# Post-LayerNorm attention and FFN kernel: the transposes of the normalised activations go from f32 to bf16, with casts on VectorE

## The chip, the cores and the metric

The kernel runs on the 8 NeuronCores of one Trainium2 chip, two dies of four. Each core computes one of the 8 sequences of the batch and none waits for another. The metric is the device time of the slowest core, in microseconds (us).

## The reference

Per core, x is 2048 x 1024 f32. The computation is one attention layer and one linear layer, each with a residual sum and a LayerNorm:

```python
q, k, v = x @ w_q.T + b_q, x @ w_k.T + b_k, x @ w_v.T + b_v      # 129, 129 and 1024 wide
k_full, v_full = concat([k_0, k]), concat([v_0, v])              # one sink row ahead
out = softmax(q @ k_full.T) @ v_full
x1 = layernorm(x + (x + out))
W_eff = W + up_aux @ (lora_up @ (lora_down @ down_aux))
y = layernorm(x1 + (x1 @ W_eff.T + b))
```

## The kernel before

Every engine's instructions are written out by hand in one program each, and the engines wait for each other through counting semaphores: `t` counts what TensorE has finished, `v` VectorE, `sc` ScalarE, `dx[0]` and `dx[1]` the DMAs into and out of two 128 x 1024 f32 buffers `xs`. The helper names (`TC`, `VC_Y`, `T_TP`, `V_WEFF`, `SC_TP`, ...) give the value that a semaphore has once a certain step is done, so an order of steps on an engine and the table of its counts belong together: `_TORDER` (line 56) for TensorE and `_SORDER` (line 91) for ScalarE; for VectorE the counts are formulas (lines 44 to 46, 54, 55 and 83 to 88).

The stages, in order of time:

1. Projections Q, K and V, row maxima of the scores, and the exponentials of the transposed scores (lines 297 to 397). In the prologue SP loads the bias `bvbs`, `bcols` and the f32 identity `idf`; VectorE and ScalarE wait for the three (`DSY_PRO`).
2. Attention output, 16 tiles j of 128 rows (lines 401 to 424): per tile 17 x (128x1, 128x512, 128x512) matmuls. VectorE follows tile by tile: `p6a_head` (the reciprocal of the row sum, line 575, count `VC_RL`), then `p6a_ln` (residual sum, lines 582 to 585, statistics, and the normalised tile `X1f`, line 598, counts `VC_Y` and `VC_R1`).
3. The transition, where the change lies. TensorE's order is tp0, tp1, A, tp2, B, tp3, then ct(c) and tp(c+4) in turn for c = 0 to 7, then tp12, tp13, ffn0, tp14, ffn1, tp15, ffn2 to ffn15. Here tp(j) (lines 451 to 466) transposes the eight 128 x 128 f32 blocks of tile j of `X1f` into PSUM: the block is the stationary operand and the f32 identity moves; ScalarE (lines 677 to 690) copies the result as bf16 into `X1T`. Even tiles use the PSUM tile `pv1`, odd ones the two halves of `pv0`. A and B (lines 426 to 439) are the small products of the low-rank weights, ct(c) (lines 441 to 449) is the block c of their last product, and VectorE adds it to a 128 x 1024 block of W into bf16 `WeffT` (line 617, here called wf(c)). W's blocks come through `xs` by DMA from SP (lines 271 to 279): the load of block c waits for wf(c-2), which frees its buffer; blocks 0 and 1 wait for tiles 14 and 15 to have read their x (`VC_Y`). In turn ct(c) waits for wf(c-2), for its PSUM half. VectorE's order is: rl15, clearing of `Bb` (line 606), copy of A (608), copy of B (611), the LayerNorm of tile 15 (582 to 598), wf0 to wf7, then z0 to z15.
4. The FFN: ffn(j) (lines 468 to 488) is 18 matmuls of 128x512 on transposed tile j; it waits for ScalarE's copy of tp(j), and for wf7 (j < 2) or z(j-2). VectorE does z(j) (lines 495 to 528: sum and statistics), ScalarE the second LayerNorm's output, SP the store.

Of the kernel before, what the change touches and what calls it, by code (L numbers as in the profile page):

```python
# [22 lines left out]
DG_E2SPLIT = 16 * 13  # L23
DSY_PRO = 48
# [58 lines left out]
_V_Z = [0] * NT  # L83
_V_R2 = [0] * NT
_cnt = V0D + 10
for _j in range(NT):
    _cnt += 1; _V_Z[_j] = _cnt
    _cnt += 1; _V_R2[_j] = _cnt
# [17 lines left out]
_cnt = SC0C  # L106
# [19 lines left out]
def build_nc(debug=False):  # L126
    nc = bass.Bass("TRN2", target_bir_lowering=False)
# [25 lines left out]
    es = contextlib.ExitStack()  # L153
    sb = lambda name, shape, dt: es.enter_context(nc.sbuf_tensor(name, shape, dt))

    with es:
# [3 lines left out]
        Ke2 = sb("Ke2", [128, S], BF16)  # L160
# [11 lines left out]
        idf = sb("idf", [128, 128], F32)  # L172
        X1f = sb("X1f", [128, NT * D], F32)
# [50 lines left out]
        onesS = Qe2[:, 0:2048]  # L224

        with nc.Block() as blk:
# [69 lines left out]
            def _(te):  # L296
# [154 lines left out]
                def emit_tp(j):  # L451
                    te.wait_ge(v, VC_R1(j))
                    if j == 1:
                        te.wait_ge(v, VC_RL(NT - 1))
                    if j >= 2:
                        te.wait_ge(sc, SC_TP(j - 2))
                    for b in range(ND):
                        if j % 2 == 0:
                            outp = TP0[:, b * 128:(b + 1) * 128]
                        else:  # L460
                            outp = PL[b // 4][:, (b % 4) * 128:(b % 4 + 1) * 128]
                        te.matmul(outp,  # L462
                                  X1f[:, j * D + b * 128: j * D + (b + 1) * 128],
                                  idf[:, :], is_transpose=True,
                                  start=(b % 4 == 0), stop=(b % 4 == 3))
                    te.drain(fusable=True).then_inc(t, 1)
# [64 lines left out]
            def _(ve):  # L531
# [70 lines left out]
                for j in range(NT - 1):  # L602
                    p6a_head(j)
                    p6a_ln(j)
                p6a_head(NT - 1)
                ve.memset(Bb, 0.0)
                ve.wait_ge(t, T_A)
                ve.tensor_copy(Ab, FO[0][0:4, :])
                ve.drain().then_inc(v, 1)
                ve.wait_ge(t, T_B)  # L610
                ve.tensor_copy(Bb[0:50, :], FO[0][0:50, :])
                ve.drain().then_inc(v, 1)
                p6a_ln(NT - 1)
                for c in range(ND):
# [167 lines left out]
```

## Time and profile before

| what | us |
|---|---|
| median of 2 runs | 452.18 (451.15 and 453.2) |
| the profiled execution, its own time | 453.57 |
| span of its slowest core (core 6), first to last instruction | 451.8 |
| TensorE / VectorE / ScalarE busy on core 6 | 374.3 / 195.4 / 106.2 |
| transition and FFN on core 6, from the first transpose to the end | 334.2 to 451.8 |

How to read it: rows of a timeline or of stretches are in us from the start of the core's span. PE is TensorE's matmuls, PEld its loads of the stationary operand, DVE VectorE, ACT ScalarE; an engine's name with q is its sequencer. PEclk is the granted TensorE clock: 1.00 is 2.4 GHz, 0.50 is 1.2 GHz. A bracket at the end of a timeline row is the idle time of the engine before it and what ended it.

### The profile page before, as it was taken

To read this page: it belongs to the slowest core of one execution; us is meant where nothing else is said; L and a number is where in the kernel's file an instruction comes from. 1 tells how busy PE (TensorE), PEld (TensorE's weight loads), DVE (VectorE), ACT (ScalarE), POOL (GpSimd) and SP (SyncE) were. 2 spreads that over 40 slices of the span, in tenths; PEclk is the share of its full clock that TensorE was granted. 3 is DMA by queue.
4 is the path that set the end of the run, shared out by engine and by line. 5 is a ranking of instruction groups with operands and counts; after the bars stand their busy time and mean duration, and the time that the engine had idled before them with its cause. 6 is when DMAs were issued, how large, how long until landed. Compare 5 with 4: busy or idle time off the path is not lost.

```text
span 451.8 us, 5136 instructions; the slowest of 8 cores (442.7 to 451.8 us)
## 1 busy us (share of the span) xinstructions
PE 374.3 (83%) x1857; PEld 163.9 (36%) x1893; DVE 195.4 (43%) x322; ACT 106.2 (24%) x127; POOL 18.2 (4%) x38
## 2 busy tenths in 40 slices
PE   0675999999978758889999999999986788998983
PEld 0121333333423213334444444444443444333331
DVE  7000033333399920002445455355356325576764
ACT  0202200000000029881221121111233242333342
POOL 8400000000000000010000000000000000000000
PEclk9968899999899969999999999999999579999998
DMA  7999200000000020005211212112112611222323
GB/s 121 168 163 166 40 0 0 1 0 1 0 1 1 0 94 0 1 2 118 93 48 49 93 48 70 71 49 86 54 46 65 199 64 46 95 116 118 134 99 141
DMA packets 10872, 30.06 MB, mean 67 GB/s; under 512 B 1760, under 2 KB 2912, under 8 KB 10848
## 3 DMA queue, kind: packets, MB, share of 16 engines
q1 hardware_dynamic: 6400, 21.57, 13.6%
q0 software_dynamic: 4448, 8.16, 11.3%
q8 instruction: 16, 0.26, 0.2%
q14 instruction: 8, 0.07, 0.0%
HBM read 28.95 MB, written 8.39 MB: 83 GB/s over the span
## 4 chain that ended last, share of the span: by engine, by line
issue 39%; PEld 28%; DVE 10%; PEldq 8%; DMA 8%; ACT 2%; POOL 2%; DVEq 1%; ACTq 0%; SPq 0%; POOLq 0%
DMA AR<-xT 6%; PEld pv L421 6%; PEld pq L422 6%; PEld pv L335 5%; PEld pq L479 4%; DVE mcols L551 3%; DVE modd L554 2%; PEld pv L462 2%; PEldq L397 2%; DMA xs<-WT 2%; PEldq L488 2%; PEld pq L423 1%; DVE modd L555 1%; POOL AR L230 1%; DVE Vh L617 1%
## 5 line engine op out<-in xcount | busy, mean ns | idle before, releaser
L423 PE MATMUL pq<-Vh,AR 128*128 128x512 bf16 x255 | 96.8, 380 | 1.2
L422 PE MATMUL pq<-Vh,AR 128*128 128x512 bf16 x241 | 90.8, 377 | 0.0
L479 PE MATMUL pq<-Vh,AR 128*128 128x512 bf16 x251 | 60.0, 379 | 6.6 <-issue 5.7
L335 PE MATMUL pv<-AR 128*128 128x512 bf16 x250 | 57.5, 379 | 4.3 <-issue 4.0
L544 DVE TENSOR_TENSOR Vh<-pv,X1f 128x1024 bf16<-128x1024 f32 x16 | 19.6, 1226 | 85.8 <-PEq L339 85.8
L421 PE MATMUL pv<-Vh,AR 128*128 128x1 bf16 x256 | 42.0, 164 | 6.3 <-DVEq L576 4.8
L421 PEld LDWEIGHTS pv<-Vh,AR 128*128 128x128 bf16 x256 | 25.0, 98 | 42.5 <-issue 13.7
L479 PEld LDWEIGHTS pq<-Vh,AR 128*128 128x128 bf16 x256 | 23.8, 97 | 39.7 <-issue 13.5
L335 PEld LDWEIGHTS pv<-AR 128*128 128x128 bf16 x256 | 23.9, 97 | 37.9 <-issue 11.4
L422 PEld LDWEIGHTS pq<-Vh,AR 128*128 128x128 bf16 x256 | 24.5, 96 | 29.0
L575 DVE RECIPROCAL smalls<-pv 128x1 f32<-128x1 f32 x16 | 2.7, 168 | 73.2 <-PEq L424 73.2
L670 ACT ACTIVATE o1s<-pq,smalls 128x1024 f32<-128x1024 f32 x16 | 17.8, 1114 | 59.6 <-DVEq L576 59.6
L303 PE MATMUL pq<-AR 128*128 128x512 bf16 x31 | 11.0, 476 | 21.6 <-DMA AR<-xT 21.5
L645 ACT ACT_TABLE_LOAD x1 | 1.3, 1283 | 105.2 <-DVEq L568 105.2
L462 PE MATMUL pv<-idf,X1f 128*128 128x128 f32 x128 | 21.2, 320 | 5.4 <-issue 3.0
L423 PEld LDWEIGHTS pq<-Vh,AR 128*128 128x128 bf16 x256 | 24.5, 96 | 0.0
L462 PEld LDWEIGHTS pv<-idf,X1f 128*128 128x128 f32 x128 | 17.0, 164 | 14.1 <-issue 14.1
L707 ACT ACTIVATE o1s<-xs,smalls 128x1024 f32<-128x1024 f32 x15 | 18.6, 1241 | 11.3 <-DVEq L528 11.3
L582 DVE SCALAR_TENSOR_TENSOR ys<-xs,o1s 128x512 f32<-128x512 f32 x16 | 11.1, 692 | 21.7 <-ACT o1s L670 21.5
L551 DVE TENSOR_REDUCE mcols<-pq 128x1 f32<-128x2048 f32 x8 | 18.3, 2282 | 2.8 <-PEq L365 2.8
L512 DVE TENSOR_TENSOR xs<-X1f,pq 128x512 f32<-128x512 f32 x15 | 10.3, 688 | 17.2 <-PEq L488 17.2
L675 ACT ACTIVATE smalls<-mvp,smalls 128x1 f32<-128x1 f32 x16 | 4.7, 294 | 48.1 <-DVEq L591 48.1
(126 smaller groups left out, 432.1 us busy)
## 6 DMA issues: line engine op xcount, KB each, us to landing
xs<-x SPq DMA_DIRECT2D x16, 512.0 KB, 3.3
out<-o1s SPq DMA_DIRECT2D x15, 512.0 KB, 2.7
xs<-WT SPq DMA_DIRECT2D x8, 512.0 KB, 4.0
AR<-xT POOLq DMA_DIRECT2D x7, 512.0 KB, 20.3
AR<-wvT POOLq DMA_DIRECT2D x8, 256.0 KB, 31.1
AR<-wqkT POOLq DMA_DIRECT2D x8, 64.5 KB, 15.1
X1f<-bvb SPq DMA_DIRECT2D x1, 512.0 KB, 3.3
AR<-xT POOLq DMA_DIRECT2D x2, 256.0 KB, 8.9
```

Source lines behind the costliest of these rows:

```text
L303: te.matmul(pq[:, n0:n1], wqkb[:, c * 258: c * 258 + 128], XT[:, c * S + n0: c * S + n1], start=(c == 0), stop=(c == ND - 1))
L335: ins = te.matmul(pv[tt % 2][:, n0:n1], XT[:, c * S + tt * 128: c * S + (tt + 1) * 128], wvb[:, c * D + n0: c * D + n1], start=(c == 0), s ...
L421: te.matmul(PL[j % 2][:, 0:1], lhs, r3_, start=first, stop=last)
L422: te.matmul(PO[j % 2][:, 0:512], lhs, r1_, start=first, stop=last)
L423: te.matmul(PO[j % 2][:, 512:1024], lhs, r2_, start=first, stop=last)
L462: te.matmul(outp, X1f[:, j * D + b * 128: j * D + (b + 1) * 128], idf[:, :], is_transpose=True, start=(b % 4 == 0), stop=(b % 4 == 3))
L479: te.matmul(FO[j % 2][:, n0:n1], X1T[:, c * S + j * 128: c * S + (j + 1) * 128], WeffT[:, c * D + n0: c * D + n1], start=(c == 0), stop=False)
L544: ve.tensor_tensor(Vh[:, tt * VW: tt * VW + D], pv[tt % 2][:, :], bvbs[:, :], OP.add).then_inc(v, 1)
L551: ve.reduce_max(mcols[:, j:j + 1], pq[:, :], axis=AX).then_inc(v, 1)
L582: ve.scalar_tensor_tensor(ys[p][:, 0:512], xs[p][:, 0:512], 2.0, o1s[p][:, 0:512], OP.mult, OP.add)
L670: s.activation(o1s[p][:, :], PO[p][:, :], AF.Identity, scale=rls[p]).then_inc(sc, 1)
L707: s.activation(o1s[p][:, :], xs[p][:, :], AF.Identity, bias=nmrp[p], scale=r1p[p]).then_inc(sc, 1)
```

## The change

Each tile of `X1f` is first copied on VectorE into one of four bf16 buffers `X1B`, and tp(j) transposes that copy with a bf16 identity into bf16 PSUM tiles of their own. The buffers lie over `Ke2` (tiles 0 and 1 mod 4) and `PTsink` (2 and 3 mod 4); the PSUM tiles `ptb0` and `ptb1` lie over `pv1`. VectorE's order gets a table `_VORDER`, in which xb(j) is the copy of tile j. ScalarE copies each transposed tile with one instruction for both parities. SP loads the bf16 identity in the prologue, and `DSY_PRO` grows by that DMA.

```diff
-DSY_PRO = 48
+DSY_PRO = 64
+_VORDER = []
+for _j in range(NT - 1):
+    _VORDER += [("rl", _j), ("y", _j), ("r1", _j)]
+    if _j <= 1:
+        _VORDER.append(("xb", _j))
+_VORDER += [("rl", NT - 1), ("xb", 2), ("xb", 3), ("va", 0), ("vb", 0),
+            ("xb", 4), ("xb", 5), ("y", NT - 1), ("r1", NT - 1)]
+for _c in range(ND):
+    _VORDER += [("xb", 6 + _c), ("wf", _c)]
+_VORDER += [("xb", 14), ("xb", 15)]
+for _j in range(NT):
+    _VORDER += [("z", _j), ("r2", _j)]
...
+        idb = sb("idb", [128, 128], BF16)
...
+        ptb = [es.enter_context(nc.psum_tensor(f"ptb{i}", [128, 1024], BF16))
+               for i in range(2)]
...
+        X1B = [Ke2[:, 0:1024], Ke2[:, 1024:2048],
+               PTsink[:, 0:1024], PTsink[:, 1024:2048]]
...
+                sy.dma_start(idb[:, :], idb_d[:, :]).then_inc(dsy, 16)
...
                 def emit_tp(j):
-                    te.wait_ge(v, VC_R1(j))
-                    if j == 1:
-                        te.wait_ge(v, VC_RL(NT - 1))
+                    te.wait_ge(v, V_XB(j))
                     if j >= 2:
                         te.wait_ge(sc, SC_TP(j - 2))
                     for b in range(ND):
-                        if j % 2 == 0:
-                            outp = TP0[:, b * 128:(b + 1) * 128]
-                        else:
-                            outp = PL[b // 4][:, (b % 4) * 128:(b % 4 + 1) * 128]
-                        te.matmul(outp,
-                                  X1f[:, j * D + b * 128: j * D + (b + 1) * 128],
-                                  idf[:, :], is_transpose=True,
-                                  start=(b % 4 == 0), stop=(b % 4 == 3))
+                        te.matmul(ptb[j % 2][:, b * 128:(b + 1) * 128],
+                                  X1B[j % 4][:, b * 128:(b + 1) * 128],
+                                  idb[:, :], is_transpose=True,
+                                  start=True, stop=True)
...
+                def v_xb(j):
+                    if j >= 4:
+                        ve.wait_ge(t, T_TP(j - 4))
+                    ve.tensor_copy(X1B[j % 4],
+                                   X1f[:, j * D:(j + 1) * D]).then_inc(v, 1)
...
                 def s_tp(j):
                     s.wait_ge(t, T_TP(j))
-                    if j % 2 == 0:
-                        s.activation(
-                            bass.AP(PT, j * 128, [[NT * S, 128], [S, ND], [1, 128]]),
-                            TP0[:, :], AF.Copy).then_inc(sc, 1)
-                    else:
-                        s.activation(
-                            bass.AP(PT, j * 128, [[NT * S, 128], [S, 4], [1, 128]]),
-                            PL[0][:, :], AF.Copy)
-                        s.activation(
-                            bass.AP(PT, 4 * S + j * 128,
-                                    [[NT * S, 128], [S, 4], [1, 128]]),
-                            PL[1][:, :], AF.Copy).then_inc(sc, 1)
+                    s.activation(
+                        bass.AP(PT, j * 128, [[NT * S, 128], [S, ND], [1, 128]]),
+                        ptb[j % 2][:, :], AF.Copy).then_inc(sc, 1)
```

## Rows read from the trace of the kernel before

**Rows 1.** Span and mean granted clock of two of the cores.
```profile
core 5: 446.5 us, clock 0.972
core 6: 451.8 us, clock 0.951
```

**Rows 2.** Busy time of core 6 by stretch: us, PE, PEld, DVE, ACT, POOL, PEclk, DMA, GB/s.
```profile
334.20:346.50 12.30, 8.54 (x55) 5.64 (x56) 7.42 (x12) 6.97 (x11) 0.00 (x0) 1.00 0.08 25
346.50:366.20 19.70, 14.73 (x51) 8.41 (x52) 8.59 (x8) 5.78 (x9) 0.00 (x0) 0.57 0.58 172
...
374.90:435.50 60.60, 54.58 (x246) 23.81 (x252) 41.31 (x92) 21.27 (x29) 0.00 (x0) 1.00 0.26 105
```

**Rows 3.** Waits of core 6 from 325 us: total us, times, longest.
```profile
DVE xs L512 <- PEq L488: 17.2, 15, 7.4
```

**Rows 4.** Timeline of core 6, TensorE: start, us, line, tiles [idle before].
```profile
344.77 1.06 PE L462 MATMUL pv<-idf,X1f 128*128 128x128 f32 x8 [0.34 <-DVEq L591]
347.96 0.59 PE L446 MATMUL pq<-QmT,Vh 128*128 128x512 bf16 x2 [2.12 <-DVEq L619]
...
359.19 1.94 PE L462 MATMUL pv<-idf,X1f 128*128 128x128 f32 x8 [0.34 <-DVEq L619]
...
370.63 1.89 PE L479 MATMUL pq<-Vh,AR 128*128 128x512 bf16 x7 [0.44 <-issue]
```

**Rows 5.** Timeline of core 6, VectorE.
```profile
331.39 0.81 DVE L598 TENSOR_SCALAR X1f<-ys,smalls 128x1024 f32<-128x1024 f32 x1
334.13 0.17 DVE L575 RECIPROCAL smalls<-pv 128x1 f32<-128x1 f32 x1 [1.93 <-PEq L424]
334.66 0.91 DVE L606 MEMSET Vh<- 128x1024 bf16 x1 [0.36 <-issue]
337.80 1.21 DVE L608 CAST Vh<-pq 4x1024 bf16<-4x1024 f32 x1 [2.23 <-PEq L432]
340.01 1.22 DVE L611 CAST Vh<-pq 50x1024 bf16<-50x1024 f32 x1 [1.01 <-PEq L439]
341.49 0.69 DVE L582 SCALAR_TENSOR_TENSOR ys<-xs,o1s 128x512 f32<-128x512 f32 x1 [0.26 <-issue]
...
346.56 1.23 DVE L617 TENSOR_TENSOR Vh<-pq,xs 128x1024 bf16<-128x1024 f32 x1 [0.26 <-issue]
348.04 1.23 DVE L617 TENSOR_TENSOR Vh<-pq,xs 128x1024 bf16<-128x1024 f32 x1 [0.26 <-DMA xs<-WT]
...
366.18 1.22 DVE L617 TENSOR_TENSOR Vh<-pq,xs 128x1024 bf16<-128x1024 f32 x1 [1.63 <-PEq L449]
```

**Rows 6.** Timeline of core 3: wf1, wf7 and the first FFN matmuls.
```profile
343.74 1.23 DVE L617 TENSOR_TENSOR Vh<-pq,xs 128x1024 bf16<-128x1024 f32 x1 [0.26 <-DMA xs<-WT]
...
359.95 1.23 DVE L617 TENSOR_TENSOR Vh<-pq,xs 128x1024 bf16<-128x1024 f32 x1 [1.23 <-DMA xs<-WT]
...
361.40 1.89 PE L479 MATMUL pq<-Vh,AR 128*128 128x512 bf16 x8 [0.44 <-DVEq L619]
```

**Rows 7.** Timeline of core 6: first and last of 32 one-column matmuls, each with its load.
```profile
115.48 0.16 PE L343 MATMUL pq<-k0mb,QmT 128*128 128x1 bf16 x1 [0.34 <-issue]
...
118.78 0.17 PE L345 MATMUL pq<-k0eb,Qe 1*128 1x1 bf16 x1
```

**Rows 8.** Timelines of core 0 (two rows) and core 6, dense matmuls after an idle stretch.
```profile
158.90 1.87 PE L378 MATMUL pq<-QmT,KmT 128*128 128x512 bf16 x4 [0.23 <-issue]
...
162.26 1.18 PE L394 MATMUL pq<-Qe,Ke 128*128 128x512 bf16 x4
...
162.97 1.86 PE L378 MATMUL pq<-QmT,KmT 128*128 128x512 bf16 x4 [0.23 <-issue]
...
166.34 1.91 PE L394 MATMUL pq<-Qe,Ke 128*128 128x512 bf16 x4
```

**Rows 9.** Busy time of core 2, columns of rows 2: only tp11 to tp13, then the FFN.
```profile
363.30:368.80 5.50, 4.78 (x21) 4.07 (x22) 1.13 (x1) 2.11 (x3) 0.00 (x0) 0.50 0.00 0
369.20:371.20 2.00, 1.56 (x10) 0.64 (x9) 0.00 (x0) 1.08 (x2) 0.00 (x0) 1.00 0.00 0
```

More of the change, by code:

```diff
@@ L43 @@
 TC = lambda j: T0C + j + 1
-VC_RL = lambda j: V0C + 3 * j + 1
-VC_Y = lambda j: (V0C + 3 * j + 2) if j < NT - 1 else V0C + 49
-VC_R1 = lambda j: (V0C + 3 * j + 3) if j < NT - 1 else V0C + 50
+_VORDER = []
[10 more added lines that the diff above has]
+    _VORDER += [("z", _j), ("r2", _j)]
+_VC_RL = [0] * NT
+_VC_Y = [0] * NT
+_VC_R1 = [0] * NT
+_V_XB = [0] * NT
+_V_WEFF = [0] * ND
+_V_Z = [0] * NT
+_V_R2 = [0] * NT
+V_A = V_B = 0
+_cnt = V0C
+for _k, _j in _VORDER:
+    _cnt += 1
+    if _k == "rl":
+        _VC_RL[_j] = _cnt
+    elif _k == "y":
+        _VC_Y[_j] = _cnt
+    elif _k == "r1":
+        _VC_R1[_j] = _cnt
+    elif _k == "xb":
+        _V_XB[_j] = _cnt
+    elif _k == "va":
+        V_A = _cnt
+    elif _k == "vb":
+        V_B = _cnt
+    elif _k == "wf":
+        _V_WEFF[_j] = _cnt
+    elif _k == "z":
+        _V_Z[_j] = _cnt
+    else:
+        _V_R2[_j] = _cnt
+VC_RL = lambda j: _VC_RL[j]
+VC_Y = lambda j: _VC_Y[j]
+VC_R1 = lambda j: _VC_R1[j]
+V_XB = lambda j: _V_XB[j]
 DX_X = lambda j: 16 * (j // 2 + 1)
@@ L50 @@
 DX_FINAL = 192 + 16 * (NT // 2)
-T0D, V0D, SC0D, DG0D = T0C + NT, V0C + 3 * NT, SC0C + 2 * NT, DG_E2SPLIT
+T0D = T0C + NT
 T_A, T_B = T0D + 1, T0D + 2
 T_CT = lambda c: T0D + 2 + c + 1
-V_A, V_B = V0C + 47, V0C + 48
-V_WEFF = lambda c: V0D + 2 + c + 1
+V_WEFF = lambda c: _V_WEFF[c]
 _TORDER = ([("tp", 0), ("tp", 1), ("A", 0), ("tp", 2), ("B", 0), ("tp", 3)]
@@ L82 @@
 T_CT = lambda c: _T_CT[c]
[L83 to L88, printed above, removed]
 V_Z = lambda j: _V_Z[j]
@@ L142, in build_nc @@
     idf_d = nc.dram_tensor("idf_in", [128, 128], F32, kind="ExternalInput")
+    idb_d = nc.dram_tensor("idb_in", [128, 128], BF16, kind="ExternalInput")
     out_d = nc.dram_tensor("out", [S, D], F32, kind="ExternalOutput")
@@ L209, in build_nc @@
         pq = es.enter_context(nc.psum_tensor("pq", [128, 2048], F32))
-        pv = [es.enter_context(nc.psum_tensor(f"pv{i}", [128, 1024], F32)) for i in range(2)]
+        pv0 = es.enter_context(nc.psum_tensor("pv0", [128, 1024], F32))
+        _pv1_cm = nc.psum_tensor("pv1", [128, 1024], F32)
+        pv1 = _pv1_cm.__enter__()
+        _pv1_cm.__exit__(None, None, None)
+        pv = [pv0, pv1]
+        ptb = [es.enter_context(nc.psum_tensor(f"ptb{i}", [128, 1024], BF16))
+               for i in range(2)]
         PO = [pq[:, 0:1024], pq[:, 1024:2048]]
         PL = [pv[0][:, 0:512], pv[0][:, 512:1024]]
-        TP0 = pv[1]
         FO = PO
@@ L600, in p6a_ln, with v_va, v_vb, v_wf @@
                     ve.drain().then_inc(v, 1)
[L602 to L614, printed above, removed]
+                def v_xb(j):
[3 more added lines that the diff above has]
+                                   X1f[:, j * D:(j + 1) * D]).then_inc(v, 1)
+                def v_va(_):
+                    ve.memset(Bb, 0.0)
+                    ve.wait_ge(t, T_A)
+                    ve.tensor_copy(Ab, FO[0][0:4, :])
+                    ve.drain().then_inc(v, 1)
+                def v_vb(_):
+                    ve.wait_ge(t, T_B)
+                    ve.tensor_copy(Bb[0:50, :], FO[0][0:50, :])
+                    ve.drain().then_inc(v, 1)
+                def v_wf(c):
                     ve.wait_ge(t, T_CT(c))
@@ L619, in _ @@
                     ve.drain().then_inc(v, 1)
-                for j in range(NT):
-                    emit_z(ve, j)
+                vdisp = {"rl": p6a_head, "y": p6a_ln, "xb": v_xb,
+                         "va": v_va, "vb": v_vb, "wf": v_wf,
+                         "z": lambda j: emit_z(ve, j)}
+                for k, j in _VORDER:
+                    if k in ("r1", "r2"):
+                        continue
+                    vdisp[k](j)
             @blk.scalar
@@ L765 @@
         idf_in=np.eye(128, dtype=np.float32),
+        idb_in=np.eye(128, dtype=ml_dtypes.bfloat16),
     )
```

## The prediction

> **What bounds the kernel now.** I read the spans of all cores first. The even cores are the slow ones: core 6 needs 451.8 us at a mean clock of 0.951, core 5, the longest odd one, 446.5 at 0.972 [rows 1]. So the metric is core 6's, and part of its lag is clock. Then the stretches of core 6 [rows 2]: the transition's first part runs at clock 1.00, the 19.7 us from 346.5 on at 0.57, the FFN at 1.00 with PE busy 54.58 of 60.60 us. In the FFN VectorE waits for TensorE 17.2 us in 15 waits [rows 3]: TensorE paces it, one tile in about 4.4 us (246 matmuls, 18 a tile, in 60.6 us), so whatever delays ffn0 delays the end by as much.
>
> What holds ffn0? The timelines answer that, and differently by core. On core 6 wf7 starts at 366.18 and ffn0 only at 370.63 after [0.44 <-issue], so it is TensorE's own list (ct7, tp11, tp12, tp13) that ends last [rows 4, 5]. On core 3, at full clock, ffn0 starts 1.45 us after wf7 started and names VectorE as releaser: there the ring "wf(c-2), load of W, wf(c)" ends last, and its waits name the DMA [rows 6]. The low clock makes the difference: tp(j) takes 1.06 us at full clock and 1.94 at half [rows 4]. The transition is thus two chains side by side, and the change speeds up one (TensorE) by lengthening the other (VectorE).
>
> **What a bf16 transpose saves.** Eight f32 transposes in 1.06 us. For bf16 the trace has no such row; nearest are 32 one-column bf16 matmuls, each with its own load of a 128x128 stationary tile: 31 steps in 118.78 - 115.48 = 3.30 us, 0.106 each, though their moving part is nothing [rows 7]. The load sets that pace, and it stays. So tp(j) is 7 x 0.106 plus a last matmul of 0.17 + 0.05 (128 columns at 2.4 GHz), 0.96 us: 0.1 saved. At half clock 128 columns take 0.107 us, so the pace hardly rises: some 1.05 for 1.94, 0.9 saved. Bounds at full clock: nothing saved, or half of it (0.5). I take 0.1, from the row nearest to it.
>
> The Trainium skill ("TensorE: Matmul & The Clock Gate", section "Back-to-back issue gap") gives about 81 ns for a load with a 128-column matmul in a stream; by that tp(j) would take some 0.79 us, and an estimate of the sum would be about 0.8 us lower. Rows 7 have 106 ns for the load alone, so I stay with them.
>
> **What VectorE pays.** Sixteen casts xb(j) of 128x1024, f32 to bf16, SBUF to SBUF. The nearest row is the pass that writes `X1f`, same size and same memory, 0.81 us; the bounds are 0.69 (a pass over 512 columns with two operands) and 1.22 (a 1024-column cast out of PSUM) [rows 5]. I take 0.8. Where they lie:
> xb0 and xb1 are in the attention stage, where VectorE waits 1.93 us before each reciprocal [rows 5]: hidden. xb2 and xb3 stand ahead of the clearing of `Bb`: 334.66 + 2 x 0.8 + 0.9 = 337.2, and A's copy can't start before 337.80 - 0.2 (tp0 and tp1 are each 0.1 shorter) = 337.6 [rows 5]: hidden, with 0.4 us to spare, which a cast of 1.22 would use up and exceed by 0.4. B's copy comes 0.3 earlier (tp0, tp1, tp2). xb4 and xb5 then stand ahead of the LayerNorm of tile 15, xb6 ahead of wf0, xb7 ahead of wf1: none is covered. wf0 moves by 3 x 0.8 - 0.3 = +2.1, wf1 by 4 x 0.8 - 0.3 = +2.9. xb8 to xb13 fall into the waits for W (1.23 us before wf7 on core 3 [rows 6]); xb14 and xb15 into the 4 us before z0. Behind the casts on VectorE wait wf0 and wf1, and for these SP's loads of blocks 2 and 3, ct2 and ct3 on TensorE.
>
> **The ring.** From wf1 to wf7 are three rounds of load and sum: 366.18 - 348.04 = 18.14 us on core 6, 359.95 - 343.74 = 16.21 on core 3 [rows 5, 6]. On core 6 the last of these waits was for TensorE (ct7), which falls away, but every core loads W at the same moment, so I don't give it all of the 1.9 us: 1.0, between 0 and 1.9. wf7 moves by +2.9 - 1.0 = +1.9, to 368.1. TensorE is done with tp13 by then (0.9 less per transpose at half clock), so ffn0 follows 1.45 us after wf7's start as on core 3, at 369.5 instead of 370.63: -1.1.
>
> **The FFN's own part.** tp14 and tp15 lie between FFN tiles on TensorE: -0.2. ScalarE copies odd tiles with one instruction for two; ffn(j) waits for neither: 0. The identity's DMA, 32 KB behind three others on SP, ends long before its first reader: 0. `X1B` over `Ke2` and `PTsink` adds no wait that isn't met (tp(j-4) is long past): 0.
>
> **The clock.** Before, TensorE idles 2.12 us ahead of ct2 [rows 4] and the clock is at half soon after [rows 2]. Now ct2 starts at about 350.1, and that idle time grows to some 4.7 us. I expect the drop on all cores. After it TensorE has about 2.0 us of work (ct 2 x 512 columns at 1.2 GHz and its tail, 1.0, and a transpose 1.05) in each 2.9 us of ring (17.1 / 6), where core 6 before was busy 14.73 of 19.7 us and still near half [rows 2]; so I expect half clock at ffn0. What that costs is in rows: matmuls after an idle stretch ran at half for 162.26 - 158.90 = 3.4 us on core 0 and for 166.34 + 1.91 - 162.97 = 5.3 us on core 6 [rows 8]. Half of it is lost, 1.7 to 2.7 us; I take 2.2, and 0 as the other end, if the clock is back by then.
>
> The Trainium skill ("TensorE: Matmul & The Clock Gate", section "Part 4: PE-mode transpose") says that transposes don't count as activity for the clock the way matmuls do. By that the exchange could not change the clock. Core 2 speaks against it: in 5.5 us in which it ran f32 transposes only, the clock was 0.50, and behind them it was 1.00 [rows 9].
>
> **Sum.** -1.1 - 0.2 + 2.2 = +0.9 us on core 6: a span of 452.7, 454.5 for the profiled execution's own 453.57. That execution is 1.39 above the median of the runs; on the median it is 452.18 + 0.9 = **453.1 us**. Core 5, if its ring moves by the full +2.9, gets 446.5 + 2.9 - 0.2 + 2.2 = 451.4 and doesn't overtake.
>
> **The rivals.**
> 1. *The clock is up at ffn0.* Then -1.1 - 0.2 = -1.3, 450.9 us. For it: core 5's mean clock of 0.972 [rows 1], so a core can come out of the transition with less of it at half. Against: the longer idle time and shorter transposes. Chance 0.22. A form of its own is a clock that depends on the ct matmuls and the idle times alone, so that the exchange leaves it as it was, up before ffn0: the same 450.9, 0.03 for it by rows 9. That is the rule of the Trainium skill ("TensorE: Matmul & The Clock Gate", "Part 4: PE-mode transpose") put to this kernel.
> 2. *The cast runs like the one out of PSUM*, 1.22 us. wf7 moves by 4.9 - 0.3 + 0.4 - 1.0 = +4.0, ffn0 by +1.0, with the clock +3.0: 455.2 us. Against it: the 0.81 of the `X1f` pass. Chance 0.12.
> 3. *The low clock lasts into the FFN.* Place: ffn0 to ffn2. 18 matmuls take 3.9 us at full clock and 7.7 at half, +3.8 a tile. Three tiles: +11.4 - 1.3 = +10.1, 462.3 us; from 2.7 tiles on the kernel is slower by over 2%. For it: core 6 was near half for 19.7 us with PE busy three quarters of it [rows 2]. Against: dense matmuls got the clock back in 3.4 to 5.3 us [rows 8]. Chance 0.05.
> 4. *The change doesn't do what it says*: bf16 transposes as slow as f32 at either clock. Then core 6 pays VectorE's part and keeps tp11 to tp13 behind ct7: ffn0 at about 372, +3.4 with the clock, 455.6. Chance 0.03.
>
> **How the numbers follow.** The forecast has 0.55, the rivals 0.22 + 0.03, 0.12, 0.05 and 0.03. Low end: cast 0.69, ring 1.9 shorter: wf7 +0.6, ffn0 -2.4, no clock loss, -2.6: 449.6. High end: cast 1.22, ring not shorter, clock 2.7: +2.0 - 0.2 + 2.7 = +4.5, 456.7. With a little for the spread of runs: 449.2 to 456.8. A change of 2%, 9 us, is about what a measurement of this kernel can tell from none. Slower by that is rival 3 and little else, 0.06; faster would need nearly the whole of what the transition loses, 0.02; within 2%: 0.92.
>
> **What would show it.** In the changed profile: casts of 0.7 to 0.9 us; wf0 some 2 and wf1 some 3 us later, counted from the first transpose; tp(j) of about 0.96 us at full and 1.05 at half clock; ffn0 1.45 us after wf7's start on every core, released by VectorE; odd cores longer by 2 to 4 us, so that even and odd draw together; the first 8 to 12 FFN matmuls at 1.2 GHz. I am wrong if transposes take 0.8 us or less, if ffn0 finds the full clock on core 6, or if a core still has tp13 ending after wf7.

## The result, and the profile after

The changed kernel takes 452.01 us in the median, the kernel before, on the same chips, 453.41: a ratio of 0.9964, interval 0.995 to 0.998. It is a little faster (0.2 to 0.5%), where the forecast was 0.9 us slower. (The 452.18 that the forecast started from was the median of two executions of the kernel before; over 34 it is 453.41, so changes are compared here, not absolute times.) All eight cores, read from the timelines of one profiled execution of each kernel (us, before / after):

| core | tp0 to ffn0 | ffn0 to z0 | z0 to end | tp0 to end |
|---|---|---|---|---|
| 0 | 38.89 / 32.82 | 4.17 / 5.27 | 76.49 / 75.96 | 119.55 / 114.05 |
| 1 | 32.91 / 33.34 | 4.17 / 6.58 | 76.44 / 75.78 | 113.52 / 115.70 |
| 2 | 38.95 / 33.72 | 4.17 / 6.64 | 77.03 / 75.80 | 120.15 / 116.16 |
| 3 | 31.46 / 33.30 | 4.18 / 6.64 | 77.12 / 75.84 | 112.76 / 115.78 |
| 4 | 37.62 / 33.76 | 4.17 / 6.48 | 77.15 / 75.85 | 118.94 / 116.09 |
| 5 | 33.40 / 32.78 | 4.18 / 5.22 | 76.95 / 75.83 | 114.53 / 113.83 |
| 6 | 36.39 / 34.21 | 4.17 / 6.19 | 77.00 / 75.83 | 117.56 / 116.23 |
| 7 | 32.14 / 33.46 | 4.17 / 6.69 | 77.00 / 75.82 | 113.31 / 115.97 |

The even cores won 1.3 to 5.5 us, cores 1, 3 and 7 lost 2.2 to 3.0, core 5 won 0.7. That is the drawing together that the forecast had expected; the metric is that of the slow cores, so the sum is a gain. That the even cores are the slow ones holds for this one execution of the kernel before and not for the kernel: in another its spans were, from core 0 to 7, 443.8, 445.4, 447.4, 448.8, 446.2, 451.8, 446.6 and 446.1 us, with core 5 the slowest at a mean clock of 0.951, as core 6 is here. So a row of the table compares two executions, and what the slow cores have in common is the low clock. The spans after, with the mean clock; core 7 is now the slowest, and core 6's clock fell from 0.951 [rows 1]:

```profile
core 5: 445.2 us, clock 0.946
core 6: 447.8 us, clock 0.940
core 7: 450.6 us, clock 0.929
```

TensorE's timeline on core 7 after, which answers to rows 4:

```profile
334.63 0.61 PE L501 MATMUL ptb<-idb,Ke 128*128 128x128 bf16 x8 [0.23 <-issue]
...
344.75 1.01 PE L501 MATMUL ptb<-idb,Ke 128*128 128x128 bf16 x8 [0.33 <-issue]
348.84 1.01 PE L491 MATMUL pq<-QmT,Vh 128*128 128x512 bf16 x2 [3.07 <-DVEq L663]
...
366.60 1.01 PE L501 MATMUL ptb<-idb,Ke 128*128 128x128 bf16 x8 [0.33 <-issue]
368.09 3.57 PE L518 MATMUL pq<-Vh,AR 128*128 128x512 bf16 x8 [0.48 <-DVE PTsink L644]
...
371.88 2.56 PE L518 MATMUL pq<-Vh,AR 128*128 128x512 bf16 x8
...
374.99 0.61 PE L501 MATMUL ptb<-idb,PTsink 128*128 128x128 bf16 x8 [0.34 <-issue]
375.94 1.89 PE L518 MATMUL pq<-Vh,AR 128*128 128x512 bf16 x8 [0.34 <-issue]
```

Eight transposes take 0.61 us at full clock (before 1.06) and 1.01 at half (before 1.94). ct2 waits 3.07 us (before 2.12). The first eight FFN matmuls take 3.57 us, the next eight 2.56, and those of ffn1, behind tp14 at 374.99, take 1.89: the clock comes back inside ffn0, on all cores after 5 to 13 of its 18 matmuls. The bracket of ffn0 names a cast as releaser, but it starts 0.48 us behind the end of tp13 (366.60 + 1.01) and 0.96 behind that of wf7 (365.91 + 1.23), so TensorE's own list is last here. Tp13 ends 0.2 to 0.7 us after wf7 on cores 0, 2, 3, 5 and 7, at the same moment on core 6, and only on cores 1 and 4 is the ring last. VectorE's timeline on core 7, to be set against rows 5:

```profile
334.81 1.29 DVE L644 CAST PTsink<-X1f 128x1024 bf16<-128x1024 f32 x2
336.27 0.91 DVE L648 MEMSET Vh<- 128x1024 bf16 x1 [0.16 <-issue]
337.13 1.21 DVE L650 CAST Vh<-pq 4x1024 bf16<-4x1024 f32 x1
339.23 1.22 DVE L655 CAST Vh<-pq 50x1024 bf16<-50x1024 f32 x1 [0.89 <-PEq L484]
340.63 1.29 DVE L644 CAST Ke<-X1f 128x1024 bf16<-128x1024 f32 x2 [0.19 <-PEq L505]
...
346.84 0.69 DVE L644 CAST PTsink<-X1f 128x1024 bf16<-128x1024 f32 x1 [0.18 <-issue]
347.44 1.22 DVE L661 TENSOR_TENSOR Vh<-pq,xs 128x1024 bf16<-128x1024 f32 x1
348.85 0.69 DVE L644 CAST PTsink<-X1f 128x1024 bf16<-128x1024 f32 x1 [0.19 <-issue]
349.46 1.22 DVE L661 TENSOR_TENSOR Vh<-pq,xs 128x1024 bf16<-128x1024 f32 x1
...
365.91 1.23 DVE L661 TENSOR_TENSOR Vh<-pq,xs 128x1024 bf16<-128x1024 f32 x1
...
374.78 0.69 DVE L551 TENSOR_TENSOR xs<-X1f,pq 128x512 f32<-128x512 f32 x1 [6.17 <-PEq L527]
```

A cast is 0.69 us, two in a row 1.29, so 0.60 a step. wf0 starts 12.81 us after tp0 (347.44 - 334.63; before 12.3) and wf1 14.83 (before 13.8). z0 comes 6.69 us after ffn0 (before 4.17). The stretches of core 7 after, with the columns of rows 2:

```profile
334.60:340.00 5.40, 3.56 (x34) 2.22 (x35) 4.23 (x6) 3.97 (x4) 0.00 (x0) 0.92 0.00 0
340.00:368.00 28.00, 18.66 (x101) 9.02 (x98) 21.47 (x29) 10.59 (x12) 0.00 (x0) 0.50 0.43 132
368.00:374.00 6.00, 5.91 (x16) 2.18 (x17) 0.61 (x2) 0.75 (x1) 0.00 (x0) 0.56 0.00 0
```

The clock falls 4 to 5 us after tp0, on every core, and stays at half until 2 to 5 us after ffn0 has started. Before, it fell some 14 us after tp0, and the odd cores had it back 3 to 4 us later. So two things are mixed: a chain that got shorter, and a clock that got worse. The experiments take them apart. Each states its ratio to the kernel before on the same chip, with its 95% interval (run 3 has none). The runs come from three chips, on which the kernel before takes 453.5 to 454.8 us in the median, so runs are compared by their ratios rather than by their times.

### The profile page after: what moved, and what is told of

The parts are those of the page before. It is cut to its first block, busy times and chain, and to the rows that moved or that the text cites. A ratio compares the mean times of both kernels' runs of the same rounds, so it can differ in the third digit from the quotient of the medians.

```text
span 450.6 us, 5192 instructions; the slowest of 8 cores (445.2 to 450.6 us)
## 1 busy us (share of the span) xinstructions
PE 373.0 (83%) x1893; PEld 158.2 (35%) x1893; DVE 205.8 (46%) x338; ACT 105.5 (23%) x119; POOL 18.2 (4%) x38
## 4 chain that ended last, share of the span: by engine, by line
issue 37%; PEld 25%; DVE 11%; PEldq 10%; DMA 9%; ACT 3%; DVEq 2%; POOL 2%; ACTq 0%; SPq 0%; POOLq 0%
DMA AR<-xT 6%; PEld pv L466 6%; PEld pq L467 5%; PEld pv L380 5%; PEld pq L518 4%; DVE mcols L590 3%; DMA xs<-WT 3%; PEldq L527 2%; DVE modd L593 2%; PEldq L469 2%; PEldq L442 2%; PEld pq L468 1%; DVE modd L594 1%; POOL AR L274 1%; DVE Vh L661 1%
## 5 line engine op out<-in xcount | busy, mean ns | idle before, releaser
L468 PE MATMUL pq<-Vh,AR 128*128 128x512 bf16 x256 | 97.2, 380 | 0.0
L467 PE MATMUL pq<-Vh,AR 128*128 128x512 bf16 x256 | 96.4, 377 | 0.0
L518 PE MATMUL pq<-Vh,AR 128*128 128x512 bf16 x256 | 62.8, 389 | 5.6 <-issue 4.1
L380 PEld LDWEIGHTS pv<-AR 128*128 128x128 bf16 x256 | 23.9, 97 | 37.8 <-issue 11.3
L348 PE MATMUL pq<-AR 128*128 128x512 bf16 x32 | 9.4, 412 | 23.0 <-DMA AR<-xT 23.0
L729 ACT ACTIVATE AR<-ptb 128x1024 bf16<-128x1024 bf16 x16 | 16.1, 1019 | 15.3 <-PEq L505 15.3
L406 PE MATMUL pv<-KmT,QmT 128*128 128x512 bf16 x32 | 12.5, 389 | 3.7 <-DVE modd L594 3.5
```

The costliest lines, as they stand in the source:

```text
L380: ins = te.matmul(pv[tt % 2][:, n0:n1], XT[:, c * S + tt * 128: c * S + (tt + 1) * 128], wvb[:, c * D + n0: c * D + n1], start=(c == 0), s ...
L406: te.matmul(outp, QmT[:, j * 128:(j + 1) * 128], KmT[:, n0:n1], start=True, stop=False)
L467: te.matmul(PO[j % 2][:, 0:512], lhs, r1_, start=first, stop=last)
L468: te.matmul(PO[j % 2][:, 512:1024], lhs, r2_, start=first, stop=last)
L518: te.matmul(FO[j % 2][:, n0:n1], X1T[:, c * S + j * 128: c * S + (j + 1) * 128], WeffT[:, c * D + n0: c * D + n1], start=(c == 0), stop=False)
L729: s.activation(bass.AP(PT, j * 128, [[NT * S, 128], [S, ND], [1, 128]]), ptb[j % 2][:, :], AF.Copy).then_inc(sc, 1)
```

## The experiments

**1 and 2: one half of the change at a time.** First the casts alone: the changed kernel's order on VectorE, with the f32 transposes, their PSUM tiles and ScalarE's copies as before.

```diff
-                        te.matmul(ptb[j % 2][:, b * 128:(b + 1) * 128],
-                                  X1B[j % 4][:, b * 128:(b + 1) * 128],
-                                  idb[:, :], is_transpose=True,
-                                  start=True, stop=True)
+                        te.matmul(outp,
+                                  X1f[:, j * D + b * 128: j * D + (b + 1) * 128],
+                                  idf[:, :], is_transpose=True,
+                                  start=(b % 4 == 0), stop=(b % 4 == 3))
...
```

> The changed kernel with the f32 transposes of before (from X1f into the f32 PSUM tiles, ScalarE's two-instruction copies back); all 16 casts stay, each transpose still waits for its cast, nothing reads the casts. Theory (the shorter transposes carry the gain, and they are also what lets the clock fall early): this kernel pays for the casts and gains nothing, so it is slower than before by 1 to 3 us; the clock falls as before, only near ct2 (some 14 us after the first transpose), and the FFN's first tile mostly finds the full clock, z0 4.2 us after ffn0's start. Rival (the casts and the longer idle time of TensorE ahead of ct2 bring the low clock): the clock is at half at ffn0 on most cores and z0 comes 5 to 6.7 us after it.

Measured: 458.94 us, ratio 1.0131 (1.010 to 1.016). TensorE on core 3, which had been the quickest core before:

```profile
348.51 1.01 PE L488 MATMUL pq<-QmT,Vh 128*128 128x512 bf16 x2 [3.79 <-DVEq L666]
...
367.52 1.94 PE L504 MATMUL pv<-idf,X1f 128*128 128x128 f32 x8 [0.33 <-issue]
369.80 1.94 PE L504 MATMUL pv<-idf,X1f 128*128 128x128 f32 x8 [0.33 <-DVE PTsink L647]
372.07 1.07 PE L504 MATMUL pv<-idf,X1f 128*128 128x128 f32 x8 [0.34 <-issue]
373.58 1.89 PE L521 MATMUL pq<-Vh,AR 128*128 128x512 bf16 x8 [0.44 <-issue]
```

The clock falls some 14 us after tp0, as before, but now, with the longer wait ahead of ct2 (3.79 us), seven cores have it back only 37.8 to 38.6 us after tp0, just ahead of tp13, and core 2 only in the FFN; and with f32 transposes at 1.94 us TensorE's own list then ends last everywhere: tp0 to ffn0 takes 40.1 to 41.2 us, against 31.5 to 39.0 before. So the theory was right on the clock and on z0 (4.2 us after ffn0 on seven cores), but not on the size: 1 to 3 us were expected, the ratio makes it 5.9.

Then the bf16 transposes without casts: a count in their place. It leaves out the conversion, so what is transposed are not the activations.

```diff
-                    ve.tensor_copy(X1B[j % 4],
-                                   X1f[:, j * D:(j + 1) * D]).then_inc(v, 1)
+                    ve.drain().then_inc(v, 1)
```

> The changed kernel without its 16 casts: VectorE only drains and counts in their place, so the bf16 transposes read whatever lies in the buffers; this leaves out the conversion of the normalised tiles. Theory (the four casts ahead of wf1 are on the path, 0.6 us each, and shorter transposes bring the low clock): wf1 comes some 2.4 us earlier counted from the first transpose (12.5 instead of 14.9), the time falls by 1 to 2.4 us against the changed kernel, and the clock still falls within 6 us of the first transpose and is at half at ffn0. Rival (casts hidden, the ring or TensorE set the end): wf7 and ffn0 don't move by more than 0.5 us. Rival on the clock (the longer idle ahead of ct2 brings it): the clock falls as late as before.

Measured: 450.23 us, ratio 0.9924 (0.990 to 0.995). wf1 comes 13.3 us after tp0 (12.5 was expected), ffn0 31.6 to 32.7. The clock in two stretches of 1 us (columns of rows 2) of this run's core 6, where tp0 starts at 332.58:

```profile
336.00:337.00 1.00, 0.54 (x2) 0.13 (x2) 0.28 (x1) 0.99 (x1) 0.00 (x0) 0.96 0.00 0
337.00:338.00 1.00, 0.67 (x8) 0.65 (x8) 0.83 (x1) 0.03 (x1) 0.00 (x0) 0.50 0.00 0
```

and of core 3 in the run with casts alone, where tp0 starts at 333.14:

```profile
347.00:348.00 1.00, 0.00 (x0) 0.00 (x0) 1.00 (x2) 0.00 (x0) 0.00 (x0) 0.90 0.25 98
348.00:349.00 1.00, 0.49 (x2) 0.14 (x2) 0.81 (x2) 0.00 (x0) 0.00 (x0) 0.50 0.00 0
```

The two runs, the kernel before and the changed one make a table:

| ratio to before | f32 transposes | bf16 transposes |
|---|---|---|
| no casts | 1 | 0.9924 |
| casts | 1.0131 | 0.9964 |

The casts cost 0.4% (1.8 us) beside bf16 transposes and 1.3% (5.9 us) beside f32 ones. The two halves don't add up. Beside f32 transposes the casts take the clock from the cores that had it back early, and on TensorE's list an f32 transpose costs 0.9 us more at half clock; beside bf16 ones the clock is low on every core anyway, and a transpose at half clock is short. And the clock falls 4 to 5 us after tp0 in the run without casts, as in the changed kernel, but some 14 us after it in the one with casts alone: it is the exchange of the transposes that brings the fall forward, not the casts. What it changes ahead of the fall is how long TensorE works: in the first 5.4 us after tp0 it is busy for 3.6 us with bf16 transposes and for 4.1 to 4.2 with f32 ones, on all cores. That this is the reason is argued, not shown.

**3: whose pace was the 0.106 us?** The price of a bf16 transpose had come from 32 one-column matmuls [rows 7]. Every second of them has a stationary tile of one row (`1*128` in the row). Here these 16 use a full tile; it leaves out the sink's bias term.

```diff
-                    ins = te.matmul(pq[:, j:j + 1], Qe2[0:1, j * 128:(j + 1) * 128],
-                                    k0eb[:, :], start=False, stop=True)
+                    ins = te.matmul(pq[:, j:j + 1], QmT[:, j * 128:(j + 1) * 128],
+                                    k0mb[:, :], start=False, stop=True)
```

> The changed kernel, with one thing altered in the sink scores: of the 32 one-column matmuls that my pace of 0.106 us came from, the 16 that load a one-row stationary tile now load a full 128-row one; this leaves the sink's bias term out. Theory a (one-row loads are the slow ones and full loads take 0.055 us or less): the step from matmul to matmul falls from 0.106 to 0.08 us or less. Theory b (a one-column matmul with its load costs 0.106 whatever the rows, and only a matmul with more columns lets the next load run ahead): it stays at 0.106.

Measured, in a single execution: 446.05 us. The step falls from 0.106 to 0.025 us. So full bf16 tiles, one behind another, do not set a pace of 0.106 us; that pace belongs to a series in which one-row tiles stand between full ones. That it took some 6 us off the whole kernel was not expected; run 7 returns to it.

**4: the clock's price.** Spare 512-column matmuls fill TensorE's waits in the transition; their result is never read.

```diff
+                WARM = {2: 1, 3: 1, 4: 2, 5: 14, 6: 3, 7: 3, 8: 3, 9: 3, 10: 3, 11: 3, 12: 3, 13: 4}
                 for k, j in _TORDER:
                     emitters[k](j)
+                    if k == "tp":
+                        for i in range(WARM.get(j, 0)):
+                            te.matmul(PL[i % 2], Vh[:, 8192:8320],
+                                      Vh[:, 8320:8832], start=True, stop=True)
```

> The changed kernel with spare 128x512 bf16 matmuls on TensorE in the transition, into the PSUM tile pv0 that nobody reads any more: one each behind tp2 and tp3, two behind tp4, fourteen behind tp5 (the idle time ahead of ct2), three behind each of tp6 to tp12, four behind tp13. Theory (the half clock at ffn0 costs some 2 us on every core): the clock stays at 1.00 through the transition, z0 comes 4.2 us after ffn0 instead of 5.2 to 6.7, and the time falls by 1.5 to 2.5 us against the changed kernel, about 3.5 against before. Rival (the spare matmuls delay the ct matmuls as much as the clock gives back, or the clock falls in spite of them): within 0.5 us of the changed kernel, or slower.

Measured: 449.65 us, ratio 0.9913 (0.989 to 0.993). ffn0 to z0 is 4.17 us again on all cores, and ffn0 follows the start of wf7 by 1.4 us on all of them: the ring is last. On cores 0, 3 and 7 the clock still fell, 4.5 to 7.1 us after tp0, but was back 3.4 to 6.8 us later, long before ffn0. The stretch of core 6:

```profile
333.00:366.00 33.00, 24.72 (x175) 11.19 (x173) 24.90 (x32) 15.06 (x16) 0.00 (x0) 1.00 0.36 112
```

Against the changed kernel that is 0.5%, 2.3 us. In the profiled executions z0 follows ffn0 by 1.1 to 2.5 us less than in the changed kernel, and ffn0 comes 0.7 us sooner after tp0 (medians of the cores, 32.7 for 33.4), so most of it is what the FFN's start had lost, and part is the transition's.

**5: the old transposes with the clock up.** If what the exchange brings is mostly a matter of clock, the f32 kernel with spare matmuls should do as well. The spare groups stand ahead of the transposes whose destination they write.

```diff
+                def spare(n, out):
+                    for i in range(n):
+                        te.matmul(out[i % 2], Vh[:, 8192:8320], Vh[:, 8320:8832],
+                                  start=True, stop=True)
+                TPH = [TP0[:, 0:512], TP0[:, 512:1024]]
                 for k, j in _TORDER:
+                    if k == "ct" and j == 2:
+                        te.wait_ge(sc, SC_TP(4))
+                        spare(9, TPH)
+                    if k == "tp" and 3 <= j <= 13:
+                        te.wait_ge(sc, SC_TP(j - 2))
+                        spare(1 if j < 6 else 3, TPH if j % 2 == 0 else PL)
                     emitters[k](j)
+                    if k == "tp" and j == 13:
+                        te.wait_ge(sc, SC_TP(12))
+                        spare(3, TPH)
```

> The kernel before (f32 transposes, no casts), with spare 512-column matmuls in TensorE's waits of the transition: nine ahead of ct2, one ahead of tp3 to tp5, three ahead of tp6 to tp13, three behind tp13; the results go into transpose destinations that are overwritten afterwards. Theory: what the exchange of transposes is worth is mostly a matter of clock; with the clock up in both, the f32 transposes (1.06 us each) fit into the waits for the ring, and without casts wf1 comes some 1 us earlier than in the changed kernel. Then the first transpose to ffn0 takes 31.5 to 32.5 us on all cores (core 3 before: 31.5 to 32 with the clock back), the first z 4.2 us after ffn0, and the median is 448 to 450 us, ratio to before 0.987 to 0.993, equal to or below the changed kernel with spare matmuls (0.991). Rival, the exchange is worth something by itself, through shorter transposes at full clock as well: the ratio stays 0.995 or above, 1 to 3 us above the changed kernel with spare matmuls, with TensorE and not the ring last ahead of ffn0.

Measured: 454.02 us, ratio 0.9982 (0.996 to 1.000): the miss that the rival had named, but not for its reason. The clock was 1.00 on all cores; TensorE was last, 3.6 to 4.8 us behind wf7's start, and the groups ahead of tp11, tp12 and tp13 and behind tp13, twelve spare matmuls of 0.22 us a step and their waits, stood on its own path (run 9 bears that out). So the run could not decide, and run 9 repeats it without them.

**6: the casts in better places.** xb4 between the copies of A and B, xb5 into tile 15's wait for its square root, wf0 and wf1 ahead of xb6 and xb7.

```diff
-_VORDER += [("rl", NT - 1), ("xb", 2), ("xb", 3), ("va", 0), ("vb", 0),
-            ("xb", 4), ("xb", 5), ("y", NT - 1), ("r1", NT - 1)]
-for _c in range(ND):
+_VORDER += [("rl", NT - 1), ("xb", 2), ("xb", 3), ("va", 0), ("xb", 4), ("vb", 0),
+            ("y", NT - 1), ("xbi", 5), ("r1", NT - 1),
+            ("wf", 0), ("wf", 1), ("xb", 6), ("xb", 7)]
+for _c in range(2, ND):
     _VORDER += [("xb", 6 + _c), ("wf", _c)]
...
```

> The changed kernel with the casts put into waits of VectorE: xb4 between the copies of A and B, xb5 into the LayerNorm of tile 15 while it waits for the square root, and wf0 and wf1 ahead of xb6 and xb7, then wf(c) behind xb(6+c) as before. Theory: casts cost by their place in the order of VectorE; wf0 and wf1 come 1.3 to 2 us earlier relative to the first transpose (wf1 at about 13 instead of 14.9), ffn0 1.0 to 1.8 us earlier; with the clock still at half until ffn0 the ratio to before is 0.992 to 0.994, near the run without casts (0.9924). Rival: the ring of W loads, not the casts, sets wf7; then wf1 moves, wf7 does not, and the ratio stays at 0.996.

Measured: 451.56 us, ratio 0.9936 (0.991 to 0.996), which overlaps that of the changed kernel. wf1 came 1.6 us earlier (13.3 us after tp0), ffn0 only 0.5 (median of the cores 32.9 for 33.4): at half clock TensorE's list ends behind wf7 on most cores (ffn0 up to 3.6 us after wf7's start). Inconclusive on the time; on the mechanism neither theory was whole.

**7: full tiles for the sink's bias term.** The moving 1x1 operand becomes a column that is zero below its first row, so the product is the same.

```diff
-        k0eb = sb("k0eb", [1, 1], BF16)
+        k0eb = sb("k0eb", [128, 1], BF16)
...
+                g.dma_start(k0eb[0:1, :], k0e_d[:, :]).then_inc(dg, 16)
...
-                    ins = te.matmul(pq[:, j:j + 1], Qe2[0:1, j * 128:(j + 1) * 128],
+                    ins = te.matmul(pq[:, j:j + 1], Qe2[:, j * 128:(j + 1) * 128],
...
+                ve.memset(k0eb[:, :], 0.0)
```

> The changed kernel with the 16 one-column matmuls of the sink's bias term given full 128-row stationary tiles: the 1x1 moving operand becomes a 128x1 column that is zero below row 0, and the stationary slice takes all rows of Qe2. Theory: the loads of a one-row slice set the pace of 0.106 us a step and make the clock fall behind them; with full tiles the 32 matmuls take under 1 us, the clock stays 1.00 from 108 to 128 us, and the score stage is 1.5 us shorter; the sum is 4 to 5 us, a median near 448, ratio to before 0.985 to 0.988. Rival: the single execution in which this was seen was low by chance or by leaving out the term's operand; then the ratio stays within 0.3% of the changed kernel's 0.9964.

Measured: 447.99 us, ratio 0.9854 (0.982 to 0.989). The gain is there again, this time with the term in place: by the ratios 1.1%, 5.0 us, against the changed kernel. First the changed kernel, core 7: the first and the last of its 32 matmuls, and the stretch around them.

```profile
115.11 0.16 PE L388 MATMUL pq<-k0mb,QmT 128*128 128x1 bf16 x1 [0.34 <-issue]
...
118.52 0.18 PE L390 MATMUL pq<-k0eb,Qe 1*128 1x1 bf16 x1
```

```profile
110.00:128.00 18.00, 16.01 (x78) 7.40 (x76) 7.43 (x7) 0.00 (x0) 0.00 (x0) 0.81 0.00 1
```

Then core 7 with full tiles, the same two views:

```profile
115.01 0.16 PE L388 MATMUL pq<-k0mb,QmT 128*128 128x1 bf16 x1 [0.34 <-issue]
...
115.78 0.16 PE L390 MATMUL pq<-k0eb,Qe 128*128 128x1 bf16 x1
```

```profile
110.00:128.00 18.00, 15.18 (x94) 6.34 (x93) 12.22 (x10) 0.00 (x0) 0.00 (x0) 1.00 0.00 0
```

3.41 us become 0.77, and the clock, which had fallen during or soon after these matmuls on all cores (stretch mean 0.81 on this core, 0.81 or 0.91 on the others), stays at 1.00 on all. From the first of them to the first score matmul takes 1.39 us instead of 3.9 to 4.1, and from there to the transposition of the packed scales 41.1 instead of 43.0 to 43.7: 2.5 + 1.8 or more.

The loads of the same matmuls show what changed. Changed kernel, core 7, then full tiles, core 7:

```profile
115.20 0.09 PEld L390 LDWEIGHTS pq<-k0eb,Qe 1*128 1x128 bf16 x1
115.30 0.10 PEld L388 LDWEIGHTS pq<-k0mb,QmT 128*128 128x128 bf16 x1
115.41 0.09 PEld L390 LDWEIGHTS pq<-k0eb,Qe 1*128 1x128 bf16 x1
```

```profile
115.01 0.10 PEld L390 LDWEIGHTS pq<-k0eb,Qe 128*128 128x128 bf16 x1
115.03 0.10 PEld L388 LDWEIGHTS pq<-k0mb,QmT 128*128 128x128 bf16 x1
115.06 0.10 PEld L390 LDWEIGHTS pq<-k0eb,Qe 128*128 128x128 bf16 x1
```

A load takes 0.09 to 0.10 us in both. Between full tiles the next one starts 0.025 us after the one before and overlaps it; where shapes alternate, each starts only when the one before has ended, and that holds for the full tile behind a one-row tile as well as for the other way round. So it may be the one row or the change of shape that keeps the loads apart: no run has a series of one-row tiles alone.

**8: all of it.** Full tiles, the order of run 6, spare matmuls in the transition (nine behind tp5, otherwise as in run 4), and 16 more in the 5.4 us in which TensorE waits for the packed scales:

```diff
+                te.wait_ge(v, V_M0 + 15)
+                for i in range(16):
+                    te.matmul(pq[:, (i % 4) * 512:(i % 4 + 1) * 512], KmT[:, 0:128],
+                              QmT[:, 0:512], start=True, stop=True)
                 te.wait_ge(sc, SC_PSINK)
...
```

> The changed kernel with all of it: full stationary tiles in the sink's bias term, the casts placed as in the reordered kernel, spare matmuls in the transition (nine behind tp5, one to four elsewhere), and 16 spare 512-column matmuls before TensorE's wait for the packed scales, so that the clock is up for the transposed scores. If the parts add up: -4.5 for the sink, -1.5 for the order, -2 for the clock in the transition, -1 to -2 for the clock in the transposed scores, from 452: 442 to 444 us, ratio to before 0.975 to 0.981. If the order of the casts is worth nothing once the clock is up, since the ring is last: 444 to 446. If the matmuls before the packed scales delay the stage they precede instead of warming it: 446 or more.

Measured: 443.43 us, ratio 0.9763 (0.974 to 0.979): the sum is what the parts gave (off the changed kernel's 0.9964, run 7 takes 0.0110, run 4 0.0051, run 6 0.0028: 0.9775, with the 16 spare matmuls still to come). How much of it is the order of the casts, it does not show. It is 2.4% faster than the kernel before and, by the ratios, some 2% faster than the changed one. In the transition the clock still fell for 3.4 us on every core, and was at full again before ffn0.

**9: run 5 without the late groups.** The edit against run 5:

```diff
-                    if k == "tp" and 3 <= j <= 13:
+                    if k == "tp" and 3 <= j <= 10:
...
-                    if k == "tp" and j == 13:
-                        te.wait_ge(sc, SC_TP(12))
-                        spare(3, TPH)
```

> As the kernel before with spare matmuls, but without those ahead of tp11, tp12 and tp13 and behind tp13, which had stood on TensorE's own path (ffn0 3.6 to 4.8 us after wf7's start, a spare group and a transpose 1.91 us). The transposes stay f32, the clock stays at full. Theory: with the clock up the ring is last ahead of ffn0 with f32 transposes too, so the first transpose to ffn0 takes 32.5 to 33.5 us as in the changed kernel with spare matmuls; what is left of the exchange is the 0.45 us of each of tp14 and tp15 in the FFN, 0.7 to 0.9 us, less the cost of the casts ahead of wf0 and wf1, 1 us: the ratio is 0.991 to 0.994. Rival: f32 transposes of 1.06 us keep TensorE last at full clock as well (ct, tp, wait, 2.3 us a round, and three transposes at the end); then ffn0 comes 34.5 us or more after the first transpose, and the ratio is 0.996 or above.

Measured: 450.04 us, ratio 0.9923 (0.990 to 0.995). Core 3's last transposes, and its stretch:

```profile
366.68 1.06 PE L462 MATMUL pv<-idf,X1f 128*128 128x128 f32 x8 [0.34 <-issue]
368.19 1.89 PE L479 MATMUL pq<-Vh,AR 128*128 128x512 bf16 x8 [0.44 <-issue]
```

```profile
335.00:368.00 33.00, 26.54 (x159) 15.93 (x159) 17.22 (x20) 15.00 (x22) 0.00 (x0) 1.00 0.35 112
```

f32 transposes, no casts, and the same time as the changed kernel with spare matmuls (0.9913, intervals overlap). tp0 to ffn0 takes 33.1 to 33.9 us, 33.2 in the middle; that the ring would be last was not so: on seven cores TensorE still ends last, by 0.9 to 1.8 us over the 1.4 of the ring. z0 to end is 76.4 to 76.5, against 75.8 in the changed kernel, so bf16 is worth 0.65 us in the FFN.

**10: the best version without the exchange.** Run 9's kernel with the full tiles of run 7 and the 16 spare matmuls of run 8.

> The f32 kernel of the run before this one, with the full stationary tiles in the sink's bias term and the 16 spare matmuls ahead of the wait for the packed scales: the same as the best version so far, without the exchange of the transposes and without casts. Best version so far: ratio 0.9763. Theory: with the clock up the exchange is worth 0 to 1.5 us; 0.976 to 0.980. Rival: the exchange is worth 2 us or more even then: 0.981 or above.

Measured: 443.24 us, ratio 0.9785 (0.976 to 0.981), against 0.9763 with the exchange. With the clock up at ffn0, the exchange is worth some 1.0 us, which the intervals, 1.2 us to either side, can't tell from nothing. On cores 0 and 5 the clock fell here 5.8 us after tp0, for 3.4 us, though TensorE had worked as long there as elsewhere (4.17 us of the first 5.4 on core 0, 4.16 on core 2): an early fall is rarer with f32 transposes, not ruled out.

## Why the prediction was wrong

**The two chains** were read rightly: TensorE's list or the ring sets ffn0, and the casts alone (run 1) and the spare matmuls (run 4) show each in turn. Which of them is last was not. The step "TensorE is done with tp13 by then" did not come true on five cores, where tp13 ends 0.2 to 0.7 us after wf7 (on core 6 the two end together); that is the third of the prediction's own signs of being wrong, as the transposes of 0.61 us are the first. "At half clock TensorE, at full clock the ring" would be too simple as well: in run 9, at full clock with f32 transposes, TensorE is last on seven cores.

**The price of a transpose failed**, and with it most of the sum. The step "The load sets that pace, and it stays", from which tp(j) came out as 7 x 0.106 plus a last matmul, 0.96 us, took the load's pace from rows in which every second tile has one row. Run 3 puts the full-tile step at 0.025 us; between two bf16 transposes it is 0.055 us at full clock and 0.107 at half, so it goes with the 128 moving columns and not with the load, and eight take 0.61 us, 0.45 saved for the 0.1 forecast. At half clock the forecast 1.05 measured 1.01. On the path: tp0 to tp2 bring B's copy 1.0 us earlier on core 6 (4.74 us after tp0 for 5.77), not 0.3; tp14 and tp15, with what hangs on them, 1.2 us in the FFN (77.00 to 75.83), not 0.2, of which run 9 gives 0.65 to the transposes at equal clock. The tiles behind tp14 and tp15 went from 5.78 to 5.33 us each, the last one from 4.09 to 4.37; the other 0.6 is tiles of up to 4.54 us for 4.38 in the kernel before, which run 9 doesn't have either, and what made those longer no run shows.

The Trainium skill ("TensorE: Matmul & The Clock Gate", section "Back-to-back issue gap") with its 81 ns had been weighed and set aside for rows 7; the estimate from it, 0.79 us, is nearer to the 0.61 measured than my 0.96, and both are too high.

**The casts**: 0.8 was taken, one takes 0.69, and behind one another they add 0.6 or less. Between B's copy and wf1 lie 10.23 us on core 6 after and 8.03 before: 2.2 for four casts, not 3.2. So wf1 moved by 1.2 us (14.97 for 13.80 after tp0), not 2.9.

**The ring** gave back 0.6 us on core 6 (17.57 for 18.14), not 1.0, and ffn0 came 1.67 after wf7, not 1.45. Against the forecast wf1 was 1.7 us earlier, the ring 0.4 longer and ffn0 0.2 later behind wf7: 1.1 us more won, -2.2 (34.21 for 36.39) instead of -1.1.

**The clock's term was right in size**: forecast +2.2, measured +2.0 on core 6 (6.19 for 4.17) and 1.1 to 2.5 on the others, and half clock at ffn0 on all cores. Its reason was not, so the size is in part luck: I expected the fall near ct2, from a wait grown to 4.7 us. It came 4 to 5 us after tp0, with the exchange of the transposes (run 2 against run 1), and the wait ahead of ct2 grew only to 3.07.

Core 6 in sum: -2.2 + 2.0 - 1.2 = -1.4, where -1.1 + 2.2 - 0.2 = +0.9 was forecast; the medians moved by -1.4. That the two agree so closely is in part chance: core 6's span fell by 4.0 us, since its tp0 also came 2.7 us earlier in this execution, and core 7 is the slowest now. Of the rivals, the clock back at ffn0 forecast nearly the right change (-1.3) by a cause that did not hold.

**Why so large a change moved so little**: the expected gain of the transposes is paid back in clock (2.3 us, run 4) and in casts (1.8 us, run 2), and at full clock there is little to gain, because the ring is nearly as long as TensorE's list (runs 9 and 10).

## What to carry to other kernels

Before making one engine's work shorter, ask what its clock does with the added idle time: here 27 spare matmuls in the old kernel's waits brought 0.8%, the new transposes without spare matmuls 0.4%, and both together 0.9%, which the intervals can't tell from the first. A price taken from the nearest row holds only if the row's shapes are the same on both operands; look at the stationary tile's rows as well. And try the halves of a change apart: casts at 0.4% beside one form of transpose cost 1.3% beside the other.

## What the runs showed of the hardware that was not expected

Stationary tiles of one row between full ones slow a series down: 0.106 us a step for 32 one-column matmuls of which half have such a tile, 0.025 when all are full (runs 3 and 7), and the clock fell to half around the first series and not around the second. The loads themselves are equally long, 0.09 and 0.10 us; only between full tiles do they overlap (run 7). Filling the tile and putting zeros into the other operand leaves the product as it is; it was worth 5.0 us here by the ratios (0.9964 to 0.9854; 4.0 by the medians, taken on different chips), more than the change studied. The Trainium skill ("TensorE: Matmul & The Clock Gate", section "LDWEIGHTS (loading the stationary operand)") says that a load's time goes by its columns, not its rows, and gives P / 1.2 ns, an estimate of 107 ns for 128 columns; the rows of loads agree on both (0.09 and 0.10 us), and what differs here is how closely loads follow one another. The Trainium skill's section "Weight-path perf modes — Fast Weight Load (FWL) and DoubleRow" of the same page names a faster load for weights of a full 128 columns that are not f32; both tiles here are such, so this condition does not tell them apart.

Transposes count for the clock. In the run with casts alone the clock held for some 14 us after tp0 with f32 transposes, and with bf16 ones it fell after 4 to 5 (3.6 us of work in the first 5.4 instead of 4.1), the matmuls between them being the same. The Trainium skill's section "Part 4: PE-mode transpose" of the same page has it that they don't count as activity in the same way; as rows 9 had suggested, the trace speaks against it here, for f32 transposes.
